# Moving the per-batch pieces of a fused attention + routed-FFN kernel to the first slot of the next head pair

## The chip, the cores and the metric

The kernel runs on one core of one Trainium2 chip. The metric is device time in microseconds (us): the median of three runs before the change is 1182.14 us (1181.52 to 1182.37). One more execution was taken with the hardware profiler; all rows below come from it. Engine names: PE is the matrix engine (PEld its weight load), DVE the vector engine, ACT the scalar engine, POOL the GpSimd engine, SP the engine whose queue issues most DMAs.

## The reference

The input is x of shape 8 x 512 x 128, float32. In outline:

```
x = x + layernorm(attention(layernorm(x)))     # 16 heads of 64, own layernorm, rotary positions
x = x + layernorm(ffn(layernorm(x)))           # 8 experts, top 1
# ffn, with xs the normalised rows:
aff    = xs @ centroids.T                      # 8 affinities for each of 4096 rows
expert = argmax(aff); alpha = sigmoid(max(aff))
y      = xs + relu(layernorm_e(xs) @ w1[e].T + b1[e]) @ w2[e].T + b2[e]
ffn    = alpha * y + (1 - alpha) * xs
```

All of it is float32; where a matmul runs in a rounded format the kernel splits its operands into a high and a low part and adds the products.

## The kernel before

Each engine has a program of its own, written out in order by Python loops; the engines meet only through semaphores. The main loop counts **head pairs**: 8 batches x 8 pairs = 64, `n` from -4 to 74 (the ends fill and drain the pipeline), with `b, q = n // 8, n % 8`. "A q1 pair" below is a pair with q = 1. Inside a pair `kt` runs through four key tiles, the **slots**. The work on one pair is spread over several loop steps:

- PE, every slot: `scores(n, kt)` (L1121 to L1127, into `st_ps`), then `max_scores` for a later pair (L1098, into `mx_ps`). In the first slot then `project_out(n - 4)` (L1162) and the projections of pair n + 3, `project_k` and `project_q` (L1064 to L1066). In the second and fourth slot `weigh` (L1138), two key tiles of probabilities times values; in the second also `denominators(n)` (L1153). In the third `project_v` (L1090, until n = 55) and `turn_max` (L1110).
- ACT: `exps(n, kt)` turns `st_ps` into probabilities (L736). There is one `st_ps`, so the next `scores` waits for it. Around it stand the copies out of PSUM, `round_qk` (L724) and, per batch, the normalisations `norm_x`, `norm_a` (L752), `norm_s` (L758) and `norm_h` (L763), four instructions each.
- DVE: `maxima` (L900), `rope_products` (L887, L888), `low_qk`, `recip`, and per batch the statistics, `choose` and `place`.
- POOL: two sums of probabilities per pair, `add_probs` (L574), then `add_rope` (L569) and `normalise` (L581); per batch three small rstd chains and `scatter` (L614), four indirect DMAs that put a batch's rows into expert order.
- SP: the swap of the rotary halves, the round trip of the denominators through DRAM, loads.

Two PSUM banks, `scr0` and `scr1`, serve everything small. `project_q` and `project_v` write `scr0`; `project_k`, `turn_max`, `denominators` and the **batch pieces** write `scr1`. A batch has five pieces on PE: transposes of normalised input (`x`, L1058), of the attention output (`o`, L1167) and of the routed rows (`xs`, L1173), the affinities (`aff`, L1179) and the ranks of rows within experts (`rank`, L1187). `extra(n)` says which piece belongs to pair n: q4 `x`, q3 `o`, q6 `xs`, q7 `aff`, and q0 `rank` of two batches back. Before the change a piece runs in the fourth slot, ahead of `weigh`. ACT reads `x`, `o` and `xs` at the end of the same pair; DVE reads `aff` at the head of `choose` and `rank` in the middle of `place`.

`choose` (DVE, q7) takes the maximum of a row's affinities (`am`), marks what is smaller (`ra`, L922), finds the first index (`rb`, `first`) and writes the one-hot `ohz` (L926), which the `rank` piece on PE multiplies. `place` (DVE, q0) makes alpha and each row's place; POOL's `scatter` follows in the next pair, q1, between `add_probs(n, 0)` and `add_rope(n + 3)`.

After the last pair the rows of all experts are worked off in 39 steps; nothing of that is changed.

Of the kernel before, what the change touches and what calls it, by code (L numbers as in the profile page):

```python
# [101 lines left out]
def clamp(v, top):  # L102
    return max(0, min(v, top))
# [19 lines left out]
def sandwich_program(nc, x, wqk, wv, wo, rope, gb, cent_t, w1x, w2t, b2, out):  # L123
# [6 lines left out]
    with ctx:  # L130
# [361 lines left out]
        def _(pool):  # L492
# [143 lines left out]
            for n in range(FIRST_PAIR, LAST_PAIR):  # L636
                b, q = n // NP, n % NP
                if 0 <= n - 1 < PAIRS:
                    add_probs(n - 1, 1)
                if 0 <= n - 3 < PAIRS:  # L640
                    normalise(n - 3)
                if q == 3 and 0 <= b and b + 2 < B:
                    rstd_x(b + 2)
                if q == 4 and 0 <= b - 1 < B:
                    rstd_a(b - 1)
                if q == 5 and 0 <= b + 2 < B and b + 2 >= 1:
                    low_x(b + 2)
                if 0 <= n < PAIRS:
                    add_probs(n, 0)
                if q == 1 and 0 <= b - 2 < B:  # L650
                    scatter(b - 2)
                if q == 5 and 0 <= b - 1 < B:
                    rstd_s(b - 1)
                if 0 <= n + LEAD < PAIRS:
                    add_rope(n + LEAD)
                if q == 4 and 0 <= b - 1 < B:
                    add_x1(b - 1)

                if fills_at(n):
                    r, experts = fills_at(n)  # L660
                    pool.wait_ge(s_fpos, r + 1)
                    for e in experts:
                        g.indirect_dma_start(out=rows[r], out_offset=bass.IndirectOffsetOnAxis(ap=fpos[:, r, e:e + 1], axis=0),
                                             in_=fill[:, :], in_offset=None).then_inc(s_fill[r], 16)
                for t in steps_at(n):
                    step(t)
# [4 lines left out]
        def _(act):  # L671
# [94 lines left out]
            def copy_xs(b):  # L766
                act.wait_ge(xs_tr, b + 1)
                ge(act, aff_mm, b)
                a.activation(xst[:, :], scr1[:, :], ACT.Copy).then_inc(xst_done, 1)
# [34 lines left out]
            for n in range(FIRST_PAIR, LAST_PAIR):  # L804
                b, q = n // NP, n % NP
                live = 0 <= n < PAIRS
                if live:
                    exps(n, 0)
                if q == 5 and 1 <= b + 2 < B:
                    high_x(b + 2)  # L810
                if 0 <= n + 2 < PAIRS:
                    round_qk(n + 2)
                if live:
                    exps(n, 1)
                if 0 <= n - 1 < PAIRS:
                    copy_o(n - 1)
                    copy_den(n - 1)
                if q == 3 and 0 <= b - 1 < B:
                    copy_out(b - 1)
                if q == 6 and 0 <= b - 1 < B:  # L820
                    norm_s(b - 1)
                if q == 0 and 0 <= b - 2 < B:
                    exp_alpha(b - 2)
                if live:
                    exps(n, 2)
                for G in v_groups(n):
                    copy_v(G)
                if 0 <= n + 1 < PAIRS:
                    lay_max(n + 1)
                if q == 4 and 0 <= b - 1 < B:  # L830
                    norm_a(b - 1)
                if q == 6 and 0 <= b - 1 < B:
                    norm_h(b - 1)
                if live:
                    exps(n, 3)
                if q == 6 and 0 <= b - 1 < B:
                    copy_xs(b - 1)
                if q == 3 and 0 <= b - 1 < B:
                    copy_a(b - 1)
                if q == 4 and 1 <= b + 2 < B:  # L840
                    turn_x(b + 2)
                if q == 3 and 0 <= b and b + 2 < B:
                    norm_x(b + 2)

                for t in steps_at(n):
                    step(t)
# [4 lines left out]
        def _(dve):  # L851
# [28 lines left out]
                stats_of([pay[:, t, X1:X1 + D] for t in range(KT)], st6, mv, q_v, 4 * KT * b + 2 * KT)  # L880

            def rope_products(j, t):
                dve.wait_ge(qk_proj, 2 * j + 2 - t)
                ge(dve, rope_added, j - 1)
                ge(dve, swap_in, 64 * j)
                ps = (scr0, scr1)[t]
                v.tensor_tensor(rope_s[:, t, :], ps[:, :], cs[:, 1, :], ALU.mult).then_inc(rope_read, 1)  # L887
                v.tensor_tensor(rope_c[:, j % 2, t, :], ps[:, :], cs[:, 0, :], ALU.mult).then_inc(rope_read, 1)  # L888
# [23 lines left out]
            def under(ap, n):  # L912
                return ap.rearrange("p (o e) -> p o e", o=1).to_broadcast([P, n, ap.shape[-1]])

            def choose(b):

                dve.wait_ge(aff_mm, b + 1)
                v.tensor_copy(af[:, :, :], scr1[:, 0:KT * E].rearrange("p (t e) -> p t e", e=E)).then_inc(aff_read, 1)
                dve.wait_ge(aff_read, b + 1)
                v.tensor_reduce(am[:, :], af[:, :, :], AX.X, ALU.max).then_inc(q_mx, 1)  # L920
                dve.wait_ge(q_mx, b + 1)
# [6 lines left out]
            def place(b):  # L928
# [3 lines left out]
                link(v.tensor_scalar(posf[:, :], ea[:, :], 1.0, None, ALU.add))  # L932
                link(v.reciprocal(pay[:, :, ALPHA], posf[:, :]))
                v.tensor_copy(pay[:, :, TOKEN].bitcast(U32), token[:, KT * b:KT * b + KT])
                dve.wait_ge(rank_mm, b + 1)
                v.tensor_copy(rk[:, :, :], scr1[:, 0:(KT + 1) * E].rearrange("p (t e) -> p t e", e=E)).then_inc(rank_read, 1)
                dve.wait_ge(rank_read, b + 1)
                link(v.tensor_tensor(ra[:, :, :], rk[:, 0:KT, :], under(of, KT), ALU.add))
                v.tensor_tensor(of, of, rk[:, KT, :], ALU.add)
# [70 lines left out]
            for n in range(FIRST_PAIR, LAST_PAIR):  # L1010
                b, q = n // NP, n % NP
                for kt in range(KT):
                    if max_of(KT * n + kt):
                        maxima(*max_of(KT * n + kt))
                    if kt == 0 and 0 <= n + LEAD < PAIRS:
                        rope_products(n + LEAD, 1)
                        rope_products(n + LEAD, 0)
                    if kt == 1 and 0 <= n - 2 < PAIRS:
                        recip(n - 2)
                    if kt == 1 and 0 <= n + 1 < PAIRS:  # L1020
# [4 lines left out]
                        stats_a(b - 1)  # L1025
                    if kt == 1 and q == 5 and 0 <= b - 1 < B:
                        stats_s(b - 1)
                    if kt == 3 and q == 7 and 0 <= b - 1 < B:
                        choose(b - 1)
                    if kt == 3 and q == 0 and 0 <= b - 2 < B:  # L1030
                        place(b - 2)


# [8 lines left out]
        def _(pe):  # L1042
# [25 lines left out]
            def project_q(n):  # L1068
                j = n + LEAD
                pe.wait_ge(p_lo, j // NP + 1)  # L1070
                pe.wait_ge(s_wlo, j % NP // 2 + 1)
                ge(pe, rope_read, 4 * j)
                ge(pe, v_read, v_made(n))
                project(scr0, j, 0)

            def project_k(n):
                j = n + LEAD
                ge(pe, rope_read, 4 * j - 2)
                ge(pe, mask_done, clamp(n + 1, PAIRS))
                extra_read(n)  # L1080
                project(scr1, j, 1)

            def project_v(n, G):
                b, half, t = G // 8, G % 8 // KT, G % KT
                pe.wait_ge(p_lo, b + 1)
                pe.wait_ge(s_vlo, half + 1)
                ge(pe, rope_read, min(4 * (n + LEAD) + 4, 4 * PAIRS))
                ge(pe, v_read, G)
                toks, cols = slice(t * P, (t + 1) * P), slice(half * N, (half + 1) * N)
                t_.matmul(scr0[:, :], xt_hi[:, b % 2, toks], wv_all[:, 1, cols], start=True, stop=False)  # L1090
# [11 lines left out]
            def turn_max(n):  # L1102
                j = n + 1
                pe.wait_ge(max_read, 4 * j + 4)
                ge(pe, rope_read, min(4 * (n + LEAD) + 2, 4 * PAIRS))
                extra_read(n)
                ge(pe, mask_done, j)
                ge(pe, den_copied, n)
# [34 lines left out]
            def denominators(n):  # L1143

                m = n - 1
                pe.wait_ge(pool_sum, 2 * m + 2)
                ge(pe, rope_read, min(4 * (n + LEAD) + 2, 4 * PAIRS))
                ge(pe, mask_done, min(n + 1, PAIRS))
                extra_read(n)
                for a in range(2):  # L1150
# [78 lines left out]
            pe.wait_ge(s_wo, 16)  # L1229
            pe.wait_ge(s_cts, 16)  # L1230

            for n in range(FIRST_PAIR, LAST_PAIR):
                for kt in range(KT):
                    s = KT * n + kt
# [2 lines left out]
                    if max_of(s):  # L1237
                        max_scores(*max_of(s))
                    if kt == 0:
                        if 0 <= n - 4 < PAIRS:  # L1240
                            project_out(n - 4)
                        if 0 <= n + LEAD < PAIRS:
                            project_k(n)
                            project_q(n)
                    if kt == 2:
                        for G in v_groups(n):
                            project_v(n, G)
                        if 0 <= n + 1 < PAIRS:
                            turn_max(n)
                    if kt == 3 and extra(n):  # L1250
                        kind, b = extra(n)
                        ge(pe, mask_done, clamp(n + 2, PAIRS))
                        ge(pe, den_copied, clamp(n, PAIRS))
                        ge(pe, rope_read, min(4 * (n + LEAD) + 2, 4 * PAIRS))
                        extra_read(n)
                        if kind == "x":
                            turn_x(b)
                        if kind == "o":
                            turn_out(b)
                        if kind == "xs":  # L1260
                            turn_xs(b)
                        if kind == "aff":
                            affinities(b)
                        if kind == "rank":
                            ranks(b)
                    if kt % 2:
                        for i in (s - 3, s - 2):
                            if 0 <= i < KT * PAIRS:
# [50 lines left out]
```

## Time and profile before

| what | value |
|---|---|
| median of three runs | 1182.14 us |
| the profiled execution's own time | 1180.07 us |
| its span (first to last instruction) | 1178.2 us |
| PE busy | 1044.4 us, 89% |
| POOL busy | 744.3 us, 63% |
| DVE busy | 709.4 us, 60% |
| ACT busy | 585.8 us, 50% |

The span has three stages: filling (to some 80 us), the loop of pairs (80 to 968 us), and the drain with the expert steps (968 to 1178 us). In the loop PE is busy without a break except in a few places, so a stretch of the loop is best read by pair: from the start of one `denominators(n)` to the start of the next. In that count a piece in the fourth slot of a pair and one in the first slot of the next pair fall in the same period.

### The profile page before, as it was taken

What the parts mean: (1) busy time and instruction counts of PE and PEld (TensorE: products, weight loads), DVE (VectorE), ACT (ScalarE), POOL (GpSimd) and SP (SyncE); (2) the same over time, 40 slices, a digit from 0 to 9 for tenths busy, and PEclk for the clock granted to TensorE, in tenths of its full rate; (3) what the DMA queues carried; (4) which work ended last, traced back from release to release, by engine and by line L of the source; (5) the groups of instructions that cost most, each with busy time, mean ns of one, the idle gap of its engine ahead of it and who ended that gap; (6) DMA issues with size and microseconds to landing.
All of it is one profiled execution on the core that took longest, in us unless ns stands there. A gap on an engine that the chain in (4) does not pass through costs nothing.

```text
span 1178.2 us, 18922 instructions
## 1 busy us (share of the span) xinstructions
PE 1044.4 (89%) x6037; PEld 571.5 (49%) x6037; DVE 709.4 (60%) x1272; ACT 585.8 (50%) x877; POOL 744.3 (63%) x599
## 2 busy tenths in 40 slices
PE   2699999999999999999999999999999995157773
PEld 1355545555554555454545454545554431156763
DVE  2467666766766676667667766766676622335553
ACT  3256555665466546654665466456644551123331
POOL 5246656685668566856686668575757664436775
PEclk9999999999999999999999999999999996579997
DMA  4112223222322232223222322232224223166651
GB/s 132 36 46 56 56 64 83 56 56 56 101 56 63 49 107 58 56 57 100 56 56 65 91 56 56 56 91 57 56 55 110 56 58 98 60 174 171 164 163 42
DMA packets 79183, 90.68 MB, mean 77 GB/s; under 512 B 36442, under 2 KB 53854, under 8 KB 79088
## 3 DMA queue, kind: packets, MB, share of 16 engines
q1 hardware_dynamic: 75280, 79.42, 27.0%
q0 software_dynamic: 3808, 10.05, 2.2%
q8 instruction: 53, 0.87, 0.3%
q14 instruction: 42, 0.34, 0.1%
HBM read 44.83 MB, written 11.49 MB: 48 GB/s over the span
## 4 chain that ended last, share of the span: by engine, by line
PE 68%; POOL 14%; issue 6%; ACT 5%; DVE 3%; DMA 2%; SPq 1%; POOLq 0%; DVEq 0%
PE bank L1138 18%; PE st_ps L1121 8%; PE bank L1162 5%; PE bank L1153 5%; PE mx_ps L1098 5%; PE st_ps L1123 4%; PE st_ps L1125 4%; PE st_ps L1127 4%; POOL out L630 3%; POOL rows L614 2%; PE bank L1064 2%; PE bank L1066 2%; PE bank L1065 2%; PE bank L1090 2%; POOL frs L623 2%
## 5 line engine op out<-in xcount | busy, mean ns | idle before, releaser
L900 DVE TENSOR_REDUCE mxp<-mx_ps 128x2 f32<-128x1024 f32 x256 | 313.2, 1224 | 272.7 <-PE mx_ps L1098 272.0
L574 POOL TENSOR_TENSOR psums<-probs 128x1024 f32<-128x1024 f32 x128 | 307.2, 2400 | 199.6 <-PE bank L1153 168.3
L736 ACT ACTIVATE probs<-st_ps 128x1024 f32<-128x1024 f32 x256 | 261.9, 1023 | 280.7 <-PE st_ps L1127 280.6
L1138 PE MATMUL bank<-probs,vals 128*64 128x512 f32 x1024 | 247.9, 605 | 0.0
L569 POOL TENSOR_TENSOR qk<-rope_c,rope_w 128x1024 f32<-128x1024 f32 x64 | 152.5, 2382 | 26.8 <-DMA rope_w<-rope_s 26.6
L1121 PE MATMUL st_ps<-qk_hi,qk_lo 64*128 64x512 f32 x512 | 128.3, 497 | 9.0 <-ACT probs L736 8.9
L581 POOL TENSOR_TENSOR onorm<-osb,rden 128x512 f32<-128x512 f32 x64 | 84.5, 1320 | 66.0 <-PE bank L1162 59.4
L1121 PEld LDWEIGHTS st_ps<-qk_hi,qk_lo 64*128 64x128 f32 x512 | 47.8, 183 | 150.3 <-issue 135.3
L1138 PEld LDWEIGHTS bank<-probs,vals 128*64 128x64 f32 x1024 | 62.1, 136 | 111.0 <-issue 106.2
L887 DVE TENSOR_TENSOR rope_s<-bank,cs 128x512 f32<-128x512 f32 x128 | 87.9, 686 | 42.5 <-PE bank L1066 42.5
L1098 PE MATMUL mx_ps<-qk_hi 64*128 64x512 f32 x512 | 104.8, 405 | 8.9 <-DVE mxp L900 5.4
L1123 PE MATMUL st_ps<-qk_lo,qk_hi 64*128 64x512 f32 x512 | 101.9, 393 | 0.0
L1125 PE MATMUL st_ps<-qk_hi 64*128 64x512 f32 x512 | 101.7, 392 | 0.0
L1127 PE MATMUL st_ps<-negm,ones_r 64*128 64x512 f32 x512 | 101.0, 390 | 0.0
L888 DVE TENSOR_TENSOR rope_c<-bank,cs 128x512 f32<-128x512 f32 x128 | 87.2, 681 | 0.0
L893 DVE TENSOR_TENSOR qk_lo<-qk,qk_hi 128x1024 fp32r<-128x1024 f32 x64 | 81.9, 1280 | 0.0
L1162 PE MATMUL bank<-onorm,wo_all 128*128 128x512 f32 x128 | 73.9, 660 | 7.8 <-POOL onorm L581 7.8
L1064 PE MATMUL bank<-xt_hi,wqk_all 128*128 128x512 f32 x128 | 75.2, 588 | 1.0 <-ACT xt L696 1.0
L713 ACT ACTIVATE osb<-bank 128x512 f32<-128x512 f32 x64 | 38.2, 598 | 75.2 <-PE bank L1138 75.2
L724 ACT ACTIVATE qk_hi<-qk 128x1024 fp32r<-128x1024 f32 x64 | 67.4, 1054 | 14.3 <-POOL qk L569 14.0
L1153 PE MATMUL bank<-psums,ones 128*32 128x512 f32 x512 | 68.2, 605 | 0.0
L1221 PE MATMUL bank<-w2s,hcol 128*128 x312 | 44.8, 286 | 26.0 <-ACT hcol L788 19.3
(153 smaller groups left out, 1465.6 us busy)
## 6 DMA issues: line engine op xcount, KB each, us to landing
rope_w<-rope_s SPq DMA_DIRECT2D x256, 128.0 KB, 2.4
rden<-rden_row SPq DMA_DIRECT2D x128, 128.0 KB, 2.9
vals<-in_w1x SPq DMA_DIRECT2D x39, 259.0 KB, 2.9
rows_in<-rows SPq DMA_DIRECT2D x39, 194.0 KB, 2.7
xraw<-in_x SPq DMA_DIRECT2D x8, 256.0 KB, 2.9
xq<-in_x SPq DMA_DIRECT2D x8, 256.0 KB, 4.3
w2s<-in_w2t SPq DMA_DIRECT2D x8, 256.0 KB, 3.2
probs<-in_wqk SPq DMA_DIRECT2D x4, 256.0 KB, 6.6
```

The source lines that it names most:

```text
L569: g.tensor_tensor(qk[:, j % 2, :, :], rope_c[:, j % 2, :, :], rope_w[:, :, :], ALU.add).then_inc(rope_added, 1)
L574: g.tensor_tensor(psums[:, half, :, :], probs[:, n % 2, 2 * half, :, :], probs[:, n % 2, 2 * half + 1, :, :], ALU.add).then_inc(pool_sum, 1)
L736: a.activation(probs[:, n % 2, kt, :, :], st_ps[:, :, :], ACT.Exp, scale=SCALE).then_inc(exp_done, 1)
L900: v.tensor_reduce(mxp[:, j % 2, qt, 0:P:DH], mx_ps[:, :, :], AX.X, ALU.max).then_inc(max_read, 1)
L1098: ins = t_.matmul(mx_ps[:, h, :], qk_hi[halves(h), j % 3, 0, qt * P:(qt + 1) * P], qk_hi[halves(h), j % 3, 1, :], start=True, stop=True)
L1121: t_.matmul(st_ps[:, h, :], lo[halves(h), 1, ks], hi[halves(h), 0, :], start=True, stop=False)
L1123: t_.matmul(st_ps[:, h, :], hi[halves(h), 1, ks], lo[halves(h), 0, :], start=False, stop=False)
L1125: t_.matmul(st_ps[:, h, :], hi[halves(h), 1, ks], hi[halves(h), 0, :], start=False, stop=False)
L1127: ins = t_.matmul(st_ps[:, h, :], ones_r[halves(h), :], negm[halves(h), n % 2, :], start=False, stop=True)
L1138: ins = t_.matmul(o_ps[halves(h), :], vals[:, b % 2, kt, c0:c0 + DH], probs[:, n % 2, kt, h, :], start=(kt == 0), stop=(kt == KT - 1))
L1153: ins = t_.matmul(scr1[c0:c0 + HALF, :], ones[:, 0:HALF], psums[:, a, h, :], start=True, stop=True, tile_position=(0, c0))
L1162: t_.matmul(out_ps[:, :], wo_all[:, p, :], onorm[:, :], start=(p == 0), stop=(p == NP - 1)).then_inc(out_mm, 1)
```

## The change

Nothing is added or taken away in arithmetic. What moves:

- PE: each piece of `extra(n)` runs one slot later, in the first slot of pair n + 1, behind `scores` and `max_scores` and ahead of `project_out`. `project_q` now comes before `project_k`, and the waits of `scr0` and `scr1` users change places with it.
- ACT: `copy_a`, `copy_xs` and `turn_x` stand right behind `exps(n, 0)` of the next pair; `exp_alpha` moves from q0 to q1.
- DVE: the copies of `aff` and `rank` out of `scr1` become functions of their own, in the first slot of q0 and q1; `choose` moves from the fourth slot of q7 to that of q0, `place` from q0 to q1. After the last pair both stand in the first slot.
- POOL: `scatter` moves from q1 to q2 (behind the last pair it stays at q1).

```diff
@@ POOL @@
-                if q == 1 and 0 <= b - 2 < B:
+                if q == (2 if n < PAIRS else 1) and 0 <= b - 2 < B:
                     scatter(b - 2)
@@ ACT @@
                     exps(n, 0)
+                if q == 4 and 0 <= b - 1 < B:
+                    copy_a(b - 1)
                 if q == 5 and 1 <= b + 2 < B:
+                    turn_x(b + 2)
                     high_x(b + 2)
+                if q == 7 and 0 <= b - 1 < B:
+                    copy_xs(b - 1)
...
-                if q == 0 and 0 <= b - 2 < B:
+                if q == 1 and 0 <= b - 2 < B:
                     exp_alpha(b - 2)
@@ DVE @@
-                dve.wait_ge(qk_proj, 2 * j + 2 - t)
+                dve.wait_ge(qk_proj, 2 * j + 1 + t)
...
+            def copy_rank(b):
+                dve.wait_ge(rank_mm, b + 1)
+                v.tensor_copy(rk[:, :, :], scr1[:, 0:(KT + 1) * E].rearrange("p (t e) -> p t e", e=E)).then_inc(rank_read, 1)
...
+                    if kt == 0 and q == 0 and 0 <= b - 2 < B:
+                        copy_aff(b - 2)
+                    if kt == 0 and q == 1 and 0 <= b - 2 < B:
+                        copy_rank(b - 2)
...
-                    if kt == 3 and q == 7 and 0 <= b - 1 < B:
-                        choose(b - 1)
-                    if kt == 3 and q == 0 and 0 <= b - 2 < B:
+                    if kt == (3 if n < PAIRS else 0) and q == 0 and 0 <= b - 2 < B:
+                        choose(b - 2)
+                    if kt == (3 if n < PAIRS else 0) and q == 1 and 0 <= b - 2 < B:
                         place(b - 2)
@@ PE @@
                     if kt == 0:
+                        if extra(n - 1):
+                            extra_step(n - 1, *extra(n - 1))
                         if 0 <= n - 4 < PAIRS:
                             project_out(n - 4)
                         if 0 <= n + LEAD < PAIRS:
+                            project_q(n)
                             project_k(n)
-                            project_q(n)
...
-                    if kt == 3 and extra(n):
```

On PE, at the step from a q0 pair to a q1 pair (n = 32 to 33), the ranks stood in the fourth slot, ahead of `weigh` (L1138):

```order
L1098 MATMUL mx_ps<-qk_hi 128x512 x2
L1187 MATMUL bank<-ohz,upper 128x40
L1187 MATMUL bank<-ohz,ones 128x40 x4
L1138 MATMUL bank<-probs,vals 64x512 x4
L1121 MATMUL st_ps<-qk_hi,qk_lo 128x512 x2
L1123 MATMUL st_ps<-qk_lo,qk_hi 128x512 x2
L1125 MATMUL st_ps<-qk_hi 128x512 x2
L1127 MATMUL st_ps<-negm,ones_r 128x512 x2
L1098 MATMUL mx_ps<-qk_hi 128x512 x2
L1162 MATMUL bank<-onorm,wo_all 128x512
```

In the changed kernel (its lines are numbered some seven higher here) the same place on PE reads:

```order
L1105 MATMUL mx_ps<-qk_hi 128x512 x2
L1145 MATMUL bank<-probs,vals 64x512 x4
L1128 MATMUL st_ps<-qk_hi,qk_lo 128x512 x2
L1130 MATMUL st_ps<-qk_lo,qk_hi 128x512 x2
L1132 MATMUL st_ps<-qk_hi 128x512 x2
L1134 MATMUL st_ps<-negm,ones_r 128x512 x2
L1105 MATMUL mx_ps<-qk_hi 128x512 x2
L1194 MATMUL bank<-ohz,upper 128x40
L1194 MATMUL bank<-ohz,ones 128x40 x4
L1169 MATMUL bank<-onorm,wo_all 128x512
```

The ranks moved behind one `weigh`, one `scores` and one `max_scores`. On DVE the same step from q0 to q1 held `place`, since `choose` had run a whole pair earlier:

```order
L893 TENSOR_TENSOR qk_lo<-qk,qk_hi 128x1024
L900 TENSOR_REDUCE mxp<-mx_ps 128x2 x2
L932 TENSOR_SCALAR posf<-ea 128x4
L933 RECIPROCAL pay<-posf 128x4
L934 CAST pay<-token 128x4
L936 COPY rk<-bank 128x40
L938 TENSOR_TENSOR ra<-rk,base 128x32
L939 TENSOR_TENSOR base<-base,rk 128x8
L940 TENSOR_TENSOR rb<-ra,ohz 128x32
L941 TENSOR_REDUCE first<-rb 128x4
L942 CAST pos<-first 128x4
L900 TENSOR_REDUCE mxp<-mx_ps 128x2
```

In the changed kernel DVE holds `choose` there, and the copy of the ranks right behind the next `maxima`:

```order
L892 TENSOR_TENSOR qk_lo<-qk,qk_hi 128x1024
L899 TENSOR_REDUCE mxp<-mx_ps 128x2 x2
L925 TENSOR_REDUCE am<-af 128x4
L927 TENSOR_TENSOR ra<-af,am 128x32
L928 SCALAR_TENSOR_TENSOR rb<-ra,iota 128x32
L930 TENSOR_REDUCE first<-rb 128x4
L931 TENSOR_TENSOR ohz<-iota,first 128x32
L899 TENSOR_REDUCE mxp<-mx_ps 128x2
L920 COPY rk<-bank 128x40
L886 TENSOR_TENSOR rope_s<-bank,cs 128x512
```

`choose` and `rank` stood four slots apart (fourth slot of q7, fourth slot of q0); they now stand in neighbouring slots (fourth of q0, first of q1).

## Rows read from the trace of the kernel before

**Rows 1.** The page, chain that ended last, by engine:

```profile
PE 68%; POOL 14%; issue 6%; ACT 5%; DVE 3%; DMA 2%; SPq 1%; POOLq 0%; DVEq 0%
```

**Rows 2.** Stretches: window, length, busy time of each engine (instructions), PEclk, DMA, GB/s:

```profile
553.46:567.39 13.93, 13.93 (x81) 6.98 (x80) 9.82 (x19) 7.33 (x9) 10.16 (x9) 1.00 0.21 53
523.80:538.97 15.17, 15.17 (x91) 8.18 (x89) 11.94 (x21) 7.42 (x10) 8.38 (x4) 1.00 0.28 72
538.97:553.46 14.49, 14.20 (x82) 6.98 (x80) 9.09 (x13) 7.33 (x9) 12.21 (x8) 1.00 0.50 135
610.38:625.46 15.08, 14.60 (x86) 7.42 (x84) 8.67 (x12) 10.53 (x18) 8.40 (x4) 1.00 0.23 56
815.12:829.32 14.20, 14.00 (x82) 7.13 (x80) 9.84 (x20) 8.87 (x13) 11.21 (x9) 1.00 0.24 59
```

**Rows 3.** Chain of waits, n = 32 to 33: start, us, what:

```profile
528.90 1.24 PE bank L1187 x10
...
533.37 1.06 PE bank L1162 x2
```

**Rows 4.** Timeline around `choose` and its neighbours: start, us, engine, line, operation:

```profile
514.95 2.36 POOL L574 TENSOR_TENSOR psums<-probs 128x1024 f32<-128x1024 f32 x1 [0.19 <-ACT probs L736]
...
517.84 0.19 DVE L926 TENSOR_TENSOR ohz<-iota,first 128x32 f32<-128x32 f32 x1
...
528.95 1.23 DVE L900 TENSOR_REDUCE mxp<-mx_ps 128x2 f32<-128x1024 f32 x1 [1.47 <-PE mx_ps L1098]
529.88 2.35 POOL L574 TENSOR_TENSOR psums<-probs 128x1024 f32<-128x1024 f32 x1 [0.17 <-ACT probs L736]
...
1014.31 0.19 DVE L926 TENSOR_TENSOR ohz<-iota,first 128x32 f32<-128x32 f32 x1
1014.65 0.62 PE L1187 MATMUL bank<-ohz,upper 128*128 128x40 f32 x2 [1.49 <-DVE ohz L926]
```

**Rows 5.** Line L922 (`ra` of `choose`): duration in ns min/median/max, first and last:

```profile
L922 DVE TENSOR_TENSOR ra<-af,am x8: 193/1762/2140, 282.2 to 1013.6; 128x32 f32<-128x32 f32 x8
```

**Rows 6.** Timeline at the end of the q6 pair n = 30:

```profile
500.35 1.01 ACT L736 ACTIVATE probs<-st_ps 128x1024 f32<-128x1024 f32 x1
...
501.82 0.50 PE L1121 MATMUL st_ps<-qk_hi,qk_lo 64*128 64x512 f32 x2
```

**Rows 7.** Timeline at the end of the q4 pair n = 52, which has no piece:

```profile
821.14 1.00 ACT L736 ACTIVATE probs<-st_ps 128x1024 f32<-128x1024 f32 x1
...
822.29 0.50 PE L1121 MATMUL st_ps<-qk_hi,qk_lo 64*128 64x512 f32 x2 [0.20 <-ACT probs L736]
```

**Rows 8.** Timeline behind the scatter of the q1 pair n = 33:

```profile
547.62 2.40 POOL L569 TENSOR_TENSOR qk<-rope_c,rope_w 128x1024 f32<-128x1024 f32 x1
...
551.16 0.50 PE L1098 MATMUL mx_ps<-qk_hi 64*128 64x512 f32 x2 [0.29 <-ACT qk_hi L724]
```

**Rows 9.** Timeline of the q2 pair n = 34, POOL and the input statistics on DVE:

```profile
556.97 2.40 POOL L569 TENSOR_TENSOR qk<-rope_c,rope_w 128x1024 f32<-128x1024 f32 x1
557.07 0.86 DVE L863 BATCH_NORM_STATS2 pst<-xraw 128x6 f32<-128x128 f32 x4
```

**Rows 10.** Timeline of `place` for the last batch, after the loop:

```profile
1014.42 0.16 DVE L932 TENSOR_SCALAR posf<-ea 128x4 f32<-128x4 f32 x1
...
1014.83 0.17 DVE L934 CAST pay<-token 128x4 uint32<-128x4 f32 x1
```

**Rows 11.** Chain of waits while the pipeline fills:

```profile
20.69 0.68 ACT xt L696
...
21.41 0.80 PE bank L1064
...
25.07 0.61 DVE rope_c L888
```

**Rows 12.** Stretch of the filling, columns as in rows 2:

```profile
20.00:61.50 41.50, 29.19 (x68) 16.38 (x68) 17.24 (x20) 9.36 (x15) 11.76 (x7) 1.00 0.17 38
```

More of the change, by code:

```diff
@@ L835, in _ @@
                     exps(n, 3)
[L836 to L841, printed above, removed]
                 if q == 3 and 0 <= b and b + 2 < B:
@@ L913, in under, with copy_aff, choose @@
                 return ap.rearrange("p (o e) -> p o e", o=1).to_broadcast([P, n, ap.shape[-1]])
-            def choose(b):
+            def copy_aff(b):
                 dve.wait_ge(aff_mm, b + 1)
                 v.tensor_copy(af[:, :, :], scr1[:, 0:KT * E].rearrange("p (t e) -> p t e", e=E)).then_inc(aff_read, 1)
+            def copy_rank(b):
+                dve.wait_ge(rank_mm, b + 1)
+                v.tensor_copy(rk[:, :, :], scr1[:, 0:(KT + 1) * E].rearrange("p (t e) -> p t e", e=E)).then_inc(rank_read, 1)
+            def choose(b):
                 dve.wait_ge(aff_read, b + 1)
@@ L934, in place @@
                 v.tensor_copy(pay[:, :, TOKEN].bitcast(U32), token[:, KT * b:KT * b + KT])
-                dve.wait_ge(rank_mm, b + 1)
-                v.tensor_copy(rk[:, :, :], scr1[:, 0:(KT + 1) * E].rearrange("p (t e) -> p t e", e=E)).then_inc(rank_read, 1)
                 dve.wait_ge(rank_read, b + 1)
@@ L1014, in _ @@
                         maxima(*max_of(KT * n + kt))
+                    if kt == 0 and q == 0 and 0 <= b - 2 < B:
+                        copy_aff(b - 2)
+                    if kt == 0 and q == 1 and 0 <= b - 2 < B:
+                        copy_rank(b - 2)
                     if kt == 0 and 0 <= n + LEAD < PAIRS:
+                        rope_products(n + LEAD, 0)
                         rope_products(n + LEAD, 1)
-                        rope_products(n + LEAD, 0)
                     if kt == 1 and 0 <= n - 2 < PAIRS:
@@ L1071, in project_q @@
                 pe.wait_ge(s_wlo, j % NP // 2 + 1)
-                ge(pe, rope_read, 4 * j)
+                ge(pe, rope_read, 4 * j - 2)
                 ge(pe, v_read, v_made(n))
@@ L1077, in project_k @@
                 j = n + LEAD
-                ge(pe, rope_read, 4 * j - 2)
+                ge(pe, rope_read, 4 * j)
                 ge(pe, mask_done, clamp(n + 1, PAIRS))
@@ L1086, in project_v @@
                 pe.wait_ge(s_vlo, half + 1)
-                ge(pe, rope_read, min(4 * (n + LEAD) + 4, 4 * PAIRS))
+                ge(pe, rope_read, min(4 * (n + LEAD) + 2, 4 * PAIRS))
                 ge(pe, v_read, G)
@@ L1104, in turn_max @@
                 pe.wait_ge(max_read, 4 * j + 4)
-                ge(pe, rope_read, min(4 * (n + LEAD) + 2, 4 * PAIRS))
+                ge(pe, rope_read, min(4 * (n + LEAD) + 4, 4 * PAIRS))
                 extra_read(n)
@@ L1146, in denominators @@
                 pe.wait_ge(pool_sum, 2 * m + 2)
-                ge(pe, rope_read, min(4 * (n + LEAD) + 2, 4 * PAIRS))
+                ge(pe, rope_read, min(4 * (n + LEAD) + 4, 4 * PAIRS))
                 ge(pe, mask_done, min(n + 1, PAIRS))
@@ L1230, in _, with extra_step @@
             pe.wait_ge(s_cts, 16)
+            def extra_step(n, kind, b):
+                ge(pe, mask_done, clamp(n + 2, PAIRS))
+                ge(pe, den_copied, clamp(n, PAIRS))
+                ge(pe, rope_read, min(4 * (n + LEAD) + 4, 4 * PAIRS))
+                extra_read(n)
+                if kind == "x":
+                    turn_x(b)
+                if kind == "o":
+                    turn_out(b)
+                if kind == "xs":
+                    turn_xs(b)
+                if kind == "aff":
+                    affinities(b)
+                if kind == "rank":
+                    ranks(b)
             for n in range(FIRST_PAIR, LAST_PAIR):
@@ L1249, in _ @@
                             turn_max(n)
-                    if kt == 3 and extra(n):
[L1251 to L1265, printed above, removed]
                     if kt % 2:
```

## The prediction

> **What bounds the kernel now.** I read the chain of waits first. PE holds 68% of it and POOL 14% [rows 1]; the POOL part belongs to the drain and the expert steps, which the change hardly touches, so the loop of pairs is what counts. Then I cut the loop into periods, one per pair, and read each against a plain one. A period without a piece lasts 13.93 us with PE busy in all of it [rows 2]. The q0 period with the ranks lasts 15.17, also full, so the ranks cost 1.24, their own length [rows 2, 3]: no wait is hidden behind that piece. The same holds for the other pieces but for two places per batch. The q1 period is 0.56 longer than a plain one (14.49): the four scatters hold POOL, `add_rope` comes only at 547.62, and `max_scores` waits for `round_qk` [rows 2, 8]. The q6 period lasts 15.08 with PE busy 14.60: there `norm_s` on ACT holds up an `exps` [rows 2].
>
> So a gain would have to come out of these two waits, about 1.1 us per batch, or out of the ends. PE's work is the same before and after.
>
> **What the change does to the two waits.** Nothing, as I read it. `norm_s` stays where it is. `scatter` moves from q1 to q2, but keeps its neighbours on POOL, `add_probs(n, 0)` ahead and `add_rope(n + 3)` behind, and the stretch of PE from `denominators(n)` to the waiting `max_scores` holds no piece in q2 either. I expect the 0.56 to reappear one period later: sum zero. Two other things on its way: the input statistics of DVE (q2, third slot) now run beside the scatters, and `rstd_x` of q3 now finds POOL late by some 5 us. The first I price as a rival below. The second is hidden: POOL is busy 10.16 of 13.93 in such a period [rows 2], and what follows `rstd_x` is wanted only in the next pair.
>
> **The new wait: ranks behind `choose`.** `choose` ends with `ohz`, and PE's `rank` waits for it. When does each come, in the pair n = 32? PE: the ranks began at 528.90 and ended at 530.14; from there to `project_out` at 533.37 lie the 3.23 us of `weigh`, `scores` and `max_scores` [rows 3]. Without the ranks in the fourth slot PE is at its new place at 528.90 + 3.23 = 532.13. DVE: `choose` starts behind `maxima`, at 528.95 + 1.23 = 530.18. Its second operation, `ra`, takes 1.76 us in the loop and 0.19 at the last of the eight, where POOL is idle [rows 5]; in the loop it ends with POOL's sum. In the q7 pair shown that sum ended at 514.95 + 2.36 = 517.31 and `ohz` at 518.03, 0.72 later. In q0 the sum ends at 529.88 + 2.35 = 532.23 [rows 4], so `ohz` is there at 532.95, and PE starts 0.15 behind it, as after the loop (1014.50 to 1014.65 [rows 4]): 533.10. PE waits 0.97 us. Behind `rank` stand `project_out`, both projections and the next `scores` on PE, so all engines wait with it and nothing takes it back. Six batches have their ranks inside the loop (n = 17 to 57): **+5.8**. Bounds: if POOL did not hold `ra`, `ohz` would be 1.57 earlier and the wait 0; with the longest `ra`, 2.14, it would be 1.35, or 8.1 in all. I take 0.97 since all in-loop cases lie at the median.
>
> By the Trainium skill (SBUF — State Buffer, section "Who interferes with whom") DVE's second SBUF port pair is shared with GpSimd and locked for a whole instruction; an operation with two SBUF inputs that comes second to a GpSimd read waits until that one ends. The trace agrees (1.76 against 0.19 us). By that rule the order of issue decides, and DVE would have to issue `ra` ahead of the sum; that gives the first rival, whose time is worked out from rows there.
>
> **Two waits that the pieces used to cover.** A piece in the fourth slot gave ACT time for `exps(n, 3)` before the next `scores`. In q6 that `exps` ends at 500.35 + 1.01 = 501.36, late because of `norm_h`; PE came to `scores` at 501.82 only because of the `xs` piece [rows 6]. That piece is some 0.6 (the period's busy 14.60 less 13.93 is 0.67, a little of it the slow restart after the wait). Without it PE is there at 501.22, and may start 0.15 after the `exps`, as in n = 52 (822.14 to 822.29 [rows 7]), at 501.51: a wait of 0.29, six times (n = 14 to 54): **+1.7**. In q4 `norm_a` does the same. The trace has a q4 pair without a piece, n = 52: its period is 14.20, 0.27 over a plain one [rows 2, 7]. Five q4 pairs (n = 12 to 44) lose their cover: **+1.35**. Bounds for both together: 0 and 11 x 0.5, about 5.5, from the 0.48 that PE idles in the q6 period already.
>
> **The ends.** After the loop, `place` of the last batch sits on the chain. Before, `posf`, the reciprocal and the token copy ran while PE did the ranks, 1014.42 to 1015.00 [rows 10]; now DVE first waits for the ranks, copies them and then does these three: **+0.5** (0.4 to 0.6), handed on to scatters, fills and everything behind. In the filling, `project_k` waited for ACT to read the first pieces (20.69 + 0.68) and started at 21.41, with `project_q` behind it; DVE's four rotary products ended at 25.07 + 0.61 = 25.68 [rows 11]. Now `project_q` need not wait and goes first, at about 20.4; at 0.43 per matmul (29.19 over 68 [rows 12]) the two are done at about 23.7 instead of starting at 21.41, and the last two products, some 0.65 each, end at 25.0: **-0.65** (0 to -1.3).
>
> **Edits that I cost at nothing.** The ACT copies behind `exps(n, 0)`, 0.6 to 0.7 each: PE has `project_out` (1.06 [rows 3]) and `project_q` to do before `project_k` wants the bank. If that cover failed, each would cost up to its length. Projections and their products in the other order: `denominators` now waits for both `scr1` products, which end about a microsecond ahead of it; in the pair after `place` half of that. `exp_alpha` and the two small DVE copies run in gaps where DVE and ACT wait for PE.
>
> **Sum.** 5.8 + 1.7 + 1.35 + 0.5 - 0.65 = 8.7. On the profiled execution's 1180.07 this is 1188.8; that execution lies 2.07 under the median of the runs, so on 1182.14 I forecast **1190.8 us**, 0.7% slower. Own range 1187 to 1194.
>
> **Rivals.**
> - *`choose` is in time.* If `ra` got in ahead of POOL's sum, the ranks would not wait: 8.7 - 5.8 = 2.9, time 1185.0. Against it: the sum starts at 529.88 and `maxima`, behind which `choose` queues, ends at 530.18, 0.3 later [rows 4]. It decides if POOL's sum starts over half a microsecond later than now. Chance 0.13.
> - *Not slower: the filling.* From 20 to 61.5 us 68 matmuls take 29.19 us, 0.43 each, where a plain period has 81 in 13.93 [rows 2, 12], though the granted clock is shown as 1.00 in both. Taking the first projection from behind its wait could bring the fast matmuls earlier. If they came at 35 to 40 instead of 61 us, about half of the stretch's PE time, 14.6 at its half, would shrink to some 8 to 10 us of gain: 1181 to 1183; earlier still, 1178. It must come before about 37 us to outweigh 8.7. Against it: gaps between PE's groups stay, for each `project_v` there waits for ACT. Chance 0.11.
> - *Scatters held by DVE.* The statistics of the next input now run beside the scatters: 0.86 [rows 9], and an estimated half of that for the four smaller instructions behind. If DVE held POOL, `add_rope` would be late by up to 1.3 in the four batches that still load input: +5, time 1196. Against it: `add_rope` beside these statistics took 2.40, as it does elsewhere (2.40) [rows 8, 9]. Chance 0.10.
> - The forecast keeps 0.66.
>
> **How the numbers follow.** A change within 0.2% (2.4 us, about what a measurement of this kernel can tell from none) ends at 1184.5. Faster: 0.07, the better part of the filling rival. Within 0.2%: 0.08, its other part (0.04) and a third of the first rival (0.04), if the small terms are smaller too. Slower: 0.85. The range of 1183.5 to 1194.5 takes in the first rival and the upper bound of the ranks (+2.3); it leaves out the third and most of the second.
>
> **What would show it.** Periods by `denominators`: q0 to q1 16.1 instead of 15.17, with PE idle ahead of the rank matmuls and DVE's `ohz` named as releaser; q1 plain, q2 14.5; q4 14.8; q6 15.35; the others as before. `ra` at 1.76 in the loop still. After the loop the first scatter half a microsecond later from the rank than now. Wrong would be: the ranks starting without a gap, or a q2 period of plain length.

## The result, and the profile after

The changed kernel takes 1188.94 us (median of 4 runs, 1188.11 to 1189.11) beside 1181.83 us for the kernel before (4 runs): ratio 1.0059, 95% interval 1.0042 to 1.0076. The forecast was 1190.8 us. That is 7.1 us more by the medians, where 8.7 more was forecast. The two profiled executions, 1189.11 and 1180.07 us, differ by 9.04, since that of the kernel before lies 1.8 under the median of its runs; it is these 9.04 that are told apart here. Stage by stage the forecast was less right than in its sum, as will be seen.

The chain of waits by engine, which answers to [rows 1]:

```profile
PE 62%; POOL 13%; issue 8%; ACT 7%; DVE 6%; DMA 2%; SPq 1%; POOLq 0%; DVEq 0%; ACTq 0%
```

DVE's share has doubled. The stretches of the kernel after, cut as in [rows 2] from one `denominators` to the next (window, length, busy time of each engine, PEclk, DMA, GB/s), here for the q0, q1, q2 and q3 pairs n = 32 to 35, the q6 pair n = 30, the q4 pair n = 52 without a piece, and the last q2 pair, n = 58:

```profile
524.46:540.54 16.08, 15.10 (x92) 8.13 (x90) 11.45 (x18) 7.32 (x9) 8.39 (x4) 1.00 0.28 68
540.54:554.47 13.93, 13.93 (x81) 6.98 (x80) 11.05 (x18) 7.43 (x10) 8.42 (x4) 1.00 0.29 74
554.47:569.51 15.04, 14.22 (x82) 7.03 (x80) 10.87 (x23) 7.33 (x9) 12.76 (x8) 1.00 0.46 125
...
569.51:583.83 14.32, 14.32 (x86) 7.37 (x84) 8.64 (x11) 9.84 (x15) 11.01 (x9) 1.00 0.18 42
...
494.50:509.63 15.13, 14.45 (x85) 7.50 (x83) 8.66 (x12) 10.53 (x18) 8.47 (x4) 1.00 0.23 55
819.56:833.79 14.23, 14.02 (x81) 7.13 (x80) 9.85 (x20) 8.87 (x13) 11.20 (x9) 1.00 0.25 59
907.67:924.55 16.88, 15.18 (x78) 6.73 (x76) 11.95 (x14) 6.73 (x8) 13.13 (x8) 0.90 0.35 98
```

q0 went from 15.17 to 16.08 and PE idles 0.98 in it; q1 became a plain period; q2 is 15.04 where 14.5 was forecast; q6 is 15.13, 0.05 over the 15.08 of before, where 15.35 was forecast; n = 52, which never had a piece, is as it was [rows 2, 7]. Summed over all pairs of one place in the batch, after less before, in us:

| place | q0 | q1 | q2 | q3 | q4 | q5 | q6 | q7 | loop | first `denominators` | behind the loop |
|---|---|---|---|---|---|---|---|---|---|---|---|
| measured | +5.6 | -3.3 | +9.1 | -1.5 | +0.1 | +0.1 | +0.1 | -0.8 | +9.35 | -1.46 | +1.1 |
| forecast | +5.8 | -3.4 | +3.4 | 0 | +1.35 | 0 | +1.7 | 0 | +8.85 | -0.65 | +0.5 |

The wait for `choose`, in the chain of waits of n = 32 (start, us, what); it answers to [rows 3]:

```profile
530.96 2.01 DVE ra L927
...
533.45 0.20 DVE ohz L931
533.65 0.14 issue
533.78 1.28 PE bank L1194 x10
535.06 0.93 PE bank L1169 x2
```

and in the timeline POOL's sum and the ranks:

```profile
530.54 2.38 POOL L574 TENSOR_TENSOR psums<-probs 128x1024 f32<-128x1024 f32 x1 [0.18 <-ACT probs L736]
...
533.78 0.39 PE L1194 MATMUL bank<-ohz,upper 128*128 128x40 f32 x2 [0.98 <-DVE ohz L931]
```

`ra` lasts 2.01, until POOL's sum ends; `ohz` ends 0.73 behind that sum, the forecast had 0.72. The ranks start at 533.78, after a wait of 0.98: forecast 0.97. `ra` over the program answers to [rows 5]. It takes 2.00 in most of the loop, not the 1.76 that the prediction named as a sign, because it starts earlier behind the start of the sum (0.42 instead of 0.65); it ends with the sum as before. The last two of the eight, both behind the loop, are short (0.27 and 0.19):

```profile
L927 DVE TENSOR_TENSOR ra<-af,am x8: 191/2004/2141, 295.1 to 1021.8; 128x32 f32<-128x32 f32 x8
```

The scatter in q2 (timeline of n = 34; compare [rows 8, 9]) shows what the forecast missed:

```profile
555.65 2.92 POOL L574 TENSOR_TENSOR psums<-probs 128x1024 f32<-128x1024 f32 x1 [4.23 <-PE bank L1160]
558.74 1.10 POOL L614 DMA_INDIRECT rows<-pay,pos  x1 [0.17 <-issue]
...
563.65 2.42 POOL L569 TENSOR_TENSOR qk<-rope_c,rope_w 128x1024 f32<-128x1024 f32 x1
...
555.14 1.19 DVE L892 TENSOR_TENSOR qk_lo<-qk,qk_hi 128x1024 fp32r<-128x1024 f32 x1
...
567.21 0.50 PE L1105 MATMUL mx_ps<-qk_hi 64*128 64x512 f32 x2 [0.82 <-ACT qk_hi L724]
```

`low_qk` (L892) started at 555.14 and ran until 556.33, and `add_probs(n, 0)` (L574), issued at 555.65, ended 2.92 later instead of 2.39. In the kernel before, in the pair that scatters there (n = 33), `low_qk` ended at 540.17, 0.02 behind the start of the sum at 540.15, and the sum took 2.39. All behind the sum on POOL, four scatters and `add_rope`, is late by the 0.53, and `max_scores` waits 0.82 instead of 0.29 [rows 8]. DVE is late because `place` now runs at the end of q1 (DVE busy 11.05 against 9.09), while the rank piece, 1.24 us of PE that used to give it time there, now stands in q0. Most of that time is itself a meeting with POOL, for the first operation of `place` starts behind POOL's second sum:

```profile
546.62 2.37 POOL L574 TENSOR_TENSOR psums<-probs 128x1024 f32<-128x1024 f32 x1 [0.17 <-ACT probs L736]
546.83 2.19 DVE L937 TENSOR_SCALAR posf<-ea 128x4 f32<-128x4 f32 x1
```

`posf` takes 2.19 here and 0.16 behind the loop [rows 10]. It took 2.17 in the q0 pairs of the kernel before as well, where the rank piece hid it. No run moved `place` alone, so that it is what makes DVE late is read from these rows. In n = 58 the two engines, POOL's sum and `low_qk`, meet in the other order:

```profile
908.84 2.38 POOL L574 TENSOR_TENSOR psums<-probs 128x1024 f32<-128x1024 f32 x1 [4.81 <-PE bank L1160]
...
908.93 3.37 DVE L892 TENSOR_TENSOR qk_lo<-qk,qk_hi 128x1024 fp32r<-128x1024 f32 x1
...
913.58 0.50 PE L1105 MATMUL mx_ps<-qk_hi 64*128 64x512 f32 x2 [1.40 <-DVE mxp L899]
914.01 3.58 PE L1145 MATMUL bank<-probs,vals 128*64 128x512 f32 x8
```

Here POOL was first by 0.09, `low_qk` took 3.37, PE waited 1.40, and the eight `weigh` matmuls behind took 3.58 instead of 1.94: half the clock (PEclk of the stretch 0.90).

By the Trainium skill (SBUF — State Buffer, section "Who interferes with whom"), a DVE instruction with two SBUF inputs and a GpSimd instruction that reads SBUF lock the port pair that they share for a whole instruction, and whoever issues second waits. The trace agrees in both orders, nearly in size: the sum took 2.92 against 2.39, 0.53 longer where 0.68 of `low_qk` was left when it was issued, and `low_qk` took 3.37 against 1.19, ending 1.08 behind the sum.

### The profile page after: what moved, and what is told of

Read it like the earlier page. It is cut to its first block, busy times and chain, and to the rows that moved or that the text cites. A ratio compares the mean times of both kernels' runs of the same rounds, so it can differ in the third digit from the quotient of the medians.

```text
span 1187.2 us, 18922 instructions
## 1 busy us (share of the span) xinstructions
PE 1039.4 (88%) x6037; PEld 571.1 (48%) x6037; DVE 709.2 (60%) x1272; ACT 586.7 (49%) x877; POOL 751.9 (63%) x599
## 4 chain that ended last, share of the span: by engine, by line
PE 62%; POOL 13%; issue 8%; ACT 7%; DVE 6%; DMA 2%; SPq 1%; POOLq 0%; DVEq 0%; ACTq 0%
PE bank L1145 15%; PE st_ps L1128 7%; PE bank L1169 5%; PE bank L1160 5%; PE mx_ps L1105 4%; PE st_ps L1130 4%; PE st_ps L1132 4%; PE st_ps L1134 4%; POOL out L630 3%; PE bank L1071 2%; PE bank L1073 2%; PE bank L1072 2%; ACT probs L736 2%; POOL frs L623 2%; PE bank L1097 2%
## 5 line engine op out<-in xcount | busy, mean ns | idle before, releaser
L574 POOL TENSOR_TENSOR psums<-probs 128x1024 f32<-128x1024 f32 x128 | 310.0, 2422 | 202.6 <-PE bank L1160 173.6
L892 DVE TENSOR_TENSOR qk_lo<-qk,qk_hi 128x1024 fp32r<-128x1024 f32 x64 | 83.4, 1304 | 0.0
```

The costliest lines, as they stand in the source:

```text
L574: g.tensor_tensor(psums[:, half, :, :], probs[:, n % 2, 2 * half, :, :], probs[:, n % 2, 2 * half + 1, :, :], ALU.add).then_inc(pool_sum, 1)
```

## The experiments

All ratios are to the kernel before, timed on the same chip. The tail from the last `denominators` to the end of the span varied between 199.9 and 202.5 us over the eleven kernels profiled, without order, so the periods tell more than the medians.

**e1: `choose` a slot earlier, in the changed kernel**

```diff
-  if kt == (3 if n < PAIRS else 0) and q == 0 and 0 <= b - 2 < B:
+  if kt == (2 if n < PAIRS else 0) and q == 0 and 0 <= b - 2 < B:
       choose(b - 2)
```

Expected: 

> The changed kernel with choose in the third slot of q0 instead of the fourth. Theory A (the fourth slot is too late for rank: is_lt is held until POOL's sum ends): behind maxima(2) of slot 2 choose starts near 528.2 in the profile's time, is held by add_rope until 530.4, ohz is there by 531.1, 2.7 us before rank needs it at 532.8; the 0.97 us wait goes in 6 periods, maxima(3) may lose 0.2 of it each: 1189 minus 4.6 to 5.8, so 1183.2 to 1184.4, q0 back to 15.1. Rival (the wait stands on the bank's copies or on PE's own order): no change, 1189, q0 stays 16.1.

Measured: 1206.08 us, ratio 1.022 (1.0199 to 1.0241). Both expectations are wrong. The timeline of n = 32:

```profile
530.03 2.15 DVE L927 TENSOR_TENSOR ra<-af,am 128x32 f32<-128x32 f32 x1
...
532.66 2.06 DVE L931 TENSOR_TENSOR ohz<-iota,first 128x32 f32<-128x32 f32 x1
...
536.00 0.50 PE L1105 MATMUL mx_ps<-qk_hi 64*128 64x512 f32 x2 [1.68 <-DVE mxp L899]
...
538.33 2.05 PE L1169 MATMUL bank<-onorm,wo_all 128*128 128x512 f32 x2
```

POOL's two instructions follow each other at 0.17 us. `add_rope` held `ra`, then the sum (532.30) held `ohz`, so the next `maxima` began 5.96 behind the one before it instead of 2.69, and PE waited 1.68 for it instead of 0.98 for the ranks. In three of the first five such pairs matmuls ran at half clock behind that wait, `project_out` 2.05 instead of 1.10, and the period came to 18.6 or 20.2; without it, 17.0. The rows show `choose` meeting POOL, and an earlier slot that also meets POOL is no cure; that this meeting is the wait of the changed kernel is settled by e7.

**e2: `low_qk` earlier in q2, in the changed kernel**

```diff
+  if kt == 0 and 0 <= n + 1 < PAIRS and q == 2 and 0 <= b - 2 < B:
+      low_qk(n + 1)            # and not in slot 1 of that pair
```

Expected: 

> The changed kernel with low_qk of q2 one slot earlier, ahead of maxima(1), in the periods that scatter. Theory A (low_qk at 555.1 starts just ahead of add_probs(n,0) and holds POOL back 0.53, and in n=58 the other way round, 3.3): add_probs(n,0) takes 2.4 again, q2 falls from 15.04 to 14.5 in five periods and from 16.9 to 14.5 in n=58: minus 5, so 1184. Theory B (DVE's statistics hold scatter on POOL): q2 stays at 15.04, 1189. Rival C (a later maxima(1) holds max_scores(2)): q2 rises to 15.3 or more, 1190.

Measured: 1186.12 us, ratio 1.0043 (1.0026 to 1.006). The sum takes 2.39 again:

```profile
551.38 1.21 DVE L892 TENSOR_TENSOR qk_lo<-qk,qk_hi 128x1024 fp32r<-128x1024 f32 x1
```

```profile
553.34 2.39 POOL L574 TENSOR_TENSOR psums<-probs 128x1024 f32<-128x1024 f32 x1 [4.25 <-PE bank L1163]
```

q2 fell to 14.5 in n = 26 to 58 (14.66 in n = 18), 5.15 in all: theory A. The whole time fell by less, 2.8 by the medians and 3.3 between the profiled runs: there n = 56 lost 1.65 to half clock behind its rank wait of 1.14, and the tail was 1.4 longer, while the filling was 1.2 shorter.

**e3: both edits**

```diff
+  if kt == (2 if n < PAIRS else 0) and q == 0 and 0 <= b - 2 < B:    # choose, as e1
+  if kt == 0 and 0 <= n + 1 < PAIRS and q == 2 and 0 <= b - 2 < B:   # low_qk, as e2
```

Expected: 

> Both edits together: choose in the third slot and low_qk early in q2. Theory A (the two losses are separate waits in separate periods): they add, minus 10, so 1178.5 to 1179.5, which would be faster than the kernel before. Rival (a common cause, such as DVE late through the whole batch): less than the sum, 1184.

Measured: 1201.89 us, ratio 1.0176 (1.0156 to 1.0197). q2 as in e2 (14.5), q0 17.0 to 20.2 as in e1: the two losses are separate, but e1's half is no gain.

**e4: only `scatter` moved, in the kernel before**

```diff
-  if q == 1 and 0 <= b - 2 < B:
+  if q == (2 if n < PAIRS else 1) and 0 <= b - 2 < B:
       scatter(b - 2)
```

Expected: 

> The kernel before with only scatter moved from q1 to q2 (place stays in q0, so DVE is on time in q2). Theory A: the 0.56 moves from q1 to q2 and nothing else, 1181.8 within 1; q1 13.93, q2 14.5. Theory B (scatter beside the statistics of DVE is what costs 0.55 more in q2): 1181.8 plus 2.8, 1184.6, and n=58 more than that.

Measured: 1180.93 us, ratio 1.000 (0.999 to 1.001). q1 and q2 of n = 33, 34:

```profile
538.69:552.62 13.93, 13.93 (x82) 6.97 (x80) 8.66 (x12) 7.33 (x9) 8.38 (x4) 1.00 0.30 77
552.62:567.11 14.49, 14.21 (x82) 7.03 (x80) 10.25 (x21) 7.33 (x9) 12.21 (x8) 1.00 0.41 118
```

The 0.56 moves and nothing is added, beside the same statistics of DVE. That rules out the rival that DVE's statistics hold the scatters, and leaves the late DVE, which the rows above put down to `place`.

**e5: only `project_q` ahead of `project_k`, in the kernel before**

```diff
-  project_k(n)
   project_q(n)
+  project_k(n)
```

Expected: 

> The kernel before with only project_q ahead of project_k (and the scratch waits that go with it); every piece, choose, place and scatter as before. Theory A (the exchange alone shortens the filling): the first denominators at 77.8 instead of 79.2 us, every later period as in the kernel before, 1.4 less in all, 1179.4. Rival (the shorter filling comes from somewhere else in the change): 79.2 and 1180.8.

Measured: 1179.32 us, ratio 0.9985 (0.9975 to 0.9996). First `denominators` at 77.02, all periods as before. With the old order it came at 79.2 and 79.0, with the new one between 76.5 and 78.3 in nine kernels.

**e6: e5, and the pieces x, o and xs in the next pair's first slot**

```diff
   if kt == 0:
+      if extra(n - 1) and extra(n - 1)[0] in ("x", "o", "xs"):
+          extra_step(n - 1, *extra(n - 1))
       if 0 <= n - 4 < PAIRS:
           project_out(n - 4)
```

Expected: 

> As e5_q_first, and the pieces x, o and xs with their copies moved to the next pair's first slot; aff, rank, choose, place and scatter as in the kernel before. Theory A (a piece in front of project_out takes the place of that matmul's own wait for its weights, 0.2 each, and the lost cover of exps(n,3) gives most of it back in q4 and q6): q3 14.3, q4 14.57, q6 15.15, the sum about minus 1.5 beside the filling's minus 1.4, so 1177.5 to 1178.5. Rival (the recorded step: the lost cover of exps(n,3) costs 3.05 and nothing is gained): 1182.4.

Measured: 1178.52 us, ratio 0.998 (0.997 to 0.9991). q3 14.30, q4 14.56, q6 15.15: theory A. Where the 0.2 comes from can be read off the starts of PE's rows. In the kernel before, n = 35, the o piece stands ahead of `weigh`, and `project_out` follows later:

```profile
572.44 0.66 PE L1167 MATMUL bank<-ident,ot 128*128 128x128 f32 x4
573.03 1.94 PE L1138 MATMUL bank<-probs,vals 128*64 128x512 f32 x8
...
576.25 1.12 PE L1162 MATMUL bank<-onorm,wo_all 128*128 128x512 f32 x2
576.81 0.79 PE L1064 MATMUL bank<-xt_hi,wqk_all 128*128 128x512 f32 x1
```

In the changed kernel the piece stands ahead of `project_out`:

```profile
577.77 0.66 PE L1174 MATMUL bank<-ident,ot 128*128 128x128 f32 x4
578.26 1.02 PE L1169 MATMUL bank<-onorm,wo_all 128*128 128x512 f32 x2
578.72 0.80 PE L1071 MATMUL bank<-xt_hi,wqk_all 128*128 128x512 f32 x1
```

From the piece to what follows it takes 0.49 instead of 0.59, and from `project_out` to the projection behind it 0.46 instead of 0.56: about 0.1 at each of the two places. The second goes with the weight loads, here in the changed kernel:

```profile
577.76 0.42 PEld L1174 LDWEIGHTS bank<-ident,ot 128*128 128x128 f32 x4 [0.36 <-issue]
578.15 0.30 PEld L1169 LDWEIGHTS bank<-onorm,wo_all 128*128 128x128 f32 x2
```

and in the kernel before:

```profile
590.78 0.30 PEld L1162 LDWEIGHTS bank<-onorm,wo_all 128*128 128x128 f32 x2 [0.37 <-issue]
```

`project_out`'s load has the idle 0.37 ahead of it when `max_scores` stands before, and none when a piece does. So theory A has the size right, but its reason, `project_out`'s wait for its weights, accounts for about half of the 0.2. That the load is the cause even of this half is read from these rows; no run took it away by itself.

**e7: `choose` where POOL is idle, and e2**

```diff
   if kt == 0 and q == 0 and 0 <= b - 2 < B:
       copy_aff(b - 2)
+      choose(b - 2)            # all but its last instruction
   ...rope_products...
+  if kt == 0 and q == 0 and 0 <= b - 2 < B:
+      one_hot(b - 2)           # ohz
+  if kt == 0 and q in (0, 2) and ...:
+      low_qk(n + 1)
```

Expected: 

> The changed kernel with choose right behind copy_aff in q0's first slot, where POOL has no long instruction, its last instruction (ohz) behind the rope products, and low_qk early in q0 and q2. Theory A (choose is late only because its is_lt and ohz meet POOL's sums): no instruction of choose lasts over 0.3 except at most one that meets normalise (1.3), rank waits for nothing, q0 15.1, q1 13.9, q2 14.5, n=58 14.5; 10.5 to 11 less than the changed kernel, so 1177 to 1178.5. Rival (rope products or maxima held by choose): q0 15.6 or more, 1181.

Measured: 1178.29 us, ratio 0.9979 (0.9969 to 0.9988). `ra` and `ohz` of n = 32:

```profile
515.51 0.19 DVE L927 TENSOR_TENSOR ra<-af,am 128x32 f32<-128x32 f32 x1
...
519.04 0.18 DVE L933 TENSOR_TENSOR ohz<-iota,first 128x32 f32<-128x32 f32 x1
```

The ranks start without a gap, q0 is 15.05, so the wait was worth 1.03 of the 16.08 (`low_qk` of q0 was moved in the same run; its part was not taken separately). The same instructions that took over 2 us beside POOL in e1 take 0.19 here. One wait of this kind stays in e7, e8 and e9: n = 57 lasts 14.13 to 14.15 instead of the 13.56 of e4, because `max_scores` waits 0.25 for `maxima` that come late behind `place`.

**e8: e7, and `scatter` behind `add_rope` in q2**

```diff
-  if q == (2 if n < PAIRS else 1) and 0 <= b - 2 < B:
-      scatter(b - 2)
   if 0 <= n + LEAD < PAIRS:
       add_rope(n + LEAD)
+  if q == (2 if n < PAIRS else 1) and 0 <= b - 2 < B:
+      scatter(b - 2)
```

Expected: 

> As e7_choose_split, and scatter behind add_rope on POOL in q2. Theory A (the 0.56 of q2 is add_rope held by the four scatters): q2 13.95 in six periods, 3.3 less than e7_choose_split, 1174. Rival (the scatters then hold add_probs(n,1) and denominators wait for it): 0.3 to 1 in each period of q2 stays or moves to q3, 1177.

Measured: 1174.95 us, ratio 0.9946 (0.9929 to 0.9962). The q2 pair n = 34 is plain, PE busy throughout:

```profile
549.52:563.46 13.94, 13.94 (x81) 7.03 (x79) 10.46 (x22) 7.33 (x9) 11.57 (x8) 1.00 0.40 119
```

So are the q2 pairs n = 18 to 50: theory A. The last one, n = 58, lasts 14.13 where the kernel before, without scatters in that pair, has 13.57. There the rival is right, and the next `denominators` wait for POOL's sum:

```profile
910.29 1.07 PE L1166 MATMUL bank<-psums,ones 128*32 128x512 f32 x8 [0.47 <-POOL psums L574]
```

**e9: e8, and `norm_a` and `norm_h` behind `exps(n, 3)`**

```diff
+  if live:
+      exps(n, 3)
   if q == 4 and 0 <= b - 1 < B:
       norm_a(b - 1)
   if q == 6 and 0 <= b - 1 < B:
       norm_h(b - 1)
-  if live:
-      exps(n, 3)
```

Expected: 

> As e8_scatter_late, and on ACT norm_a (q4) and norm_h (q6) behind exps(n,3) instead of ahead of it. Theory A (moving a piece out of the fourth slot uncovered exps(n,3), as the prediction said, and the gain of 0.2 at the piece's new place hides it in the sums): with exps(n,3) in time q4 falls from 14.57 to 14.3 in the five pairs with a piece and from 14.2 to 13.93 in n=52, q6 from 15.15 to 14.87 in six: minus 3.3, so 1171.7. Rival (exps(n,3) was in time and q4 and q6 hold nothing of that kind): no change, 1175. Rival C (add_x1 comes late and holds POOL's add_probs(n,1) until denominators wait): q4 rises by up to 1, 1175 to 1179.

Measured: 1170.27 us, ratio 0.9914 (0.9894 to 0.9934): the fastest of all, 0.9% under the kernel before. q6 (n = 30) and q4 (n = 36):

```profile
487.90:502.76 14.86, 14.38 (x85) 7.37 (x83) 8.66 (x12) 10.65 (x18) 8.45 (x4) 1.00 0.24 56
574.83:589.13 14.30, 14.30 (x85) 7.36 (x83) 9.83 (x20) 10.17 (x15) 11.56 (x10) 1.00 0.23 57
```

Against e8, q6 falls by 0.28, q4 by 0.27, n = 52 from 14.21 to 13.93: theory A.

## Why the prediction came out so

- **The rank wait, +5.8: right**, in size (0.98 per pair, 5.6 net) and in mechanism; e7 takes it away.
- **"Sum zero" for the two old waits: wrong for `scatter`.** It cost 5.8 net in q1 and q2, not 0: five batches at about 0.55, and 3.0 in n = 57 and 58. The step looked at POOL's neighbours and at the statistics, and both were right (e4). It did not carry `place`'s new position on: DVE, late behind it, met POOL's sum through `low_qk`. e2 shows the meeting; that `place` makes DVE late is read from the rows. `norm_s` in q6 is unchanged, as said.
- **Lost cover of `exps(n, 3)`, +3.05: the mechanism right, the net size wrong.** Uncovered, it costs the 0.27 to 0.29 per pair that the prediction worked out (e9). But a piece ahead of `project_out` is some 0.2 shorter on PE's path than one in the fourth slot (e6), which the prediction did not see: -1.5 in q3, and q4 and q6 come out even. `aff`, which e6 left in its old place, brings another -0.8 in q7. Net -2.0 for q3 to q7 instead of +3.05.
- **`place` behind the loop, +0.5: some 0.36.** The three operations of [rows 10] now stand behind the ranks, and in the timeline the step from the ranks' copy to the sum behind it grew:

```profile
1025.15 0.20 DVE L920 COPY rk<-bank 128x40 f32<-128x40 f32 x1 [2.51 <-PE bank L1194]
1025.26 0.16 DVE L937 TENSOR_SCALAR posf<-ea 128x4 f32<-128x4 f32 x1
...
1025.75 0.19 DVE L941 TENSOR_TENSOR ra<-rk,base 128x32 f32<-128x32 f32 x1
```

Before, `ra` began 0.24 after `rk`; now 0.60. The rest of the +1.1 lies within what the tail varies by.
- **The filling, -0.65: -1.46**, outside its bounds of 0 to -1.3. The last rotary product ended at 24.56 instead of 25.66, 1.10 earlier, since `project_q` and `project_k` ended at 23.25 and the products followed at once. Another 0.3 came from a stretch of fast matmuls (0.40 instead of 0.63) from 23.3 to 33 us:

```profile
20.00:61.50 41.50, 27.65 (x77) 15.53 (x76) 17.84 (x21) 10.76 (x17) 12.00 (x7) 0.71 0.17 38
```

The rival of an early rise of the clock thus came true in part, but it did not last: from 35 to 60 us most rows are at 0.63 again.

So the time was forecast within 2 us by luck: two errors of the mechanism cancel, 5.8 too little in q1 and q2, and 5.0 too much in q3 to q7. Only the rank wait carries the forecast by its own merit. The two ends miss as well and cancel between them, -1.46 + 1.1 = -0.3 where -0.15 was forecast.

## What to carry to other kernels

An instruction that moves takes its delay along: follow the engine that it makes late through the next pair, up to the first long instruction of the engine that it shares a port with. Small DVE operations belong where POOL is idle, not merely earlier; here `choose` a slot earlier cost another 15.5 us in the q0 periods (e1), and in a place where POOL is idle it gained 6.3 there (e7). A sum that comes out right is no proof of its terms, so compare period by period.

## What was unexpected in the hardware

A wait of PE can cost more than its length. In the q0 pairs of four kernels the matmuls behind a wait of 0.98 to 1.00 us kept full clock in ten of ten cases; behind 1.12 and 1.14 one of two fell to half clock (1.2 instead of 2.4 GHz, `project_out` at 2.03 instead of 1.10); behind 1.67 to 1.68 seven of ten, and behind 2.25 both. In n = 58, behind a wait of 1.40, both of two fell. Length alone does not decide it: at the end of the loop, in n = 62 and 63, PE waited 1.44 to 1.45 and 1.12 in each of the eleven kernels, and the clock never fell. A fall costs 1.6 or 3.2 us here (periods of 18.6 and 20.2 beside 17.0):

```profile
526.22:546.41 20.19, 18.51 (x91) 10.20 (x90) 13.96 (x19) 7.33 (x9) 8.37 (x4) 0.83 0.25 62
```

That is e1's n = 32, PEclk 0.83. And in the filling PEclk says 1.00 for the kernel before [rows 12], though its matmuls ran at 0.63 a row, as slow as the slow ones of the kernel after, whose column says 0.71 for fast and slow together: there the rows' own durations decide, not the column.
